# Shared expert by two tiles with the weights stationary, and eleven passes in place of twelve for the second product

### What does this kernel compute?

```python
def ffn(x, gate_w, w1, w2, w3, sw1, sw2, sw3, expert_bias):
    xf = x.reshape(T, dim)                                   # 8192 x 512
    scores = softmax(xf @ gate_w)
    _, sel = top_k(scores + expert_bias[None, :], 2)
    top_scores = take_along_axis(scores, sel, axis=1)
    ...
    routed_in = xf[token_idx] * top_scores_sorted[:, None]   # sorted by expert
    h = silu(ragged_dot(routed_in, w1, counts)) * ragged_dot(routed_in, w3, counts)
    routed_out = ragged_dot(h, w2, counts)
    out = silu(xf @ sw1) * (xf @ sw3) @ sw2                  # the shared expert
    return out.at[token_idx].add(routed_out)
x = layernorm(x + ffn(x, ...))
```

### What does the change do?

- In the shared stages two tiles are worked on together. For `up` a block of 128 columns of the weights is now the stationary operand and the turned x of two tiles (256 columns) streams, so that h comes out turned, and its transposes fall away. The hidden width 448 is three blocks of 128 and one of 64; the last blocks of `w1` and `w3` share one stationary operand (`w_both`, 64 columns of each). For two tiles `up` is 7 x 12 = 84 matmuls.
- In `down` of both the shared and the routed experts h lies in rows of 128, 128, 128 and 64, and the last 64 rows put the rounded part and the rest one above the other, which makes two passes of three: 11 matmuls for 12. The weights are loaded to match, by 16 or 17 smaller transfers for an expert.
- ScalarE and VectorE work by four blocks of 256 columns for two tiles; root and normalisation stand between the blocks, and the addition of x and the moments behind the split of the next x. Rings of buffers change with it, and GpSimd's gathers run further ahead.

```diff
+    def expert_core(st, name, w_both):
...
+        def up(pe, n, w):
+            pe.wait_ge(s["xlo"], GT * n + GT)
+            for b in range(KC):
+                pe.wait_ge(s["h"], KC * n + b + 1)
+                for m in range(2 if b < LAST else 1):
+                    for c in range(KC):
+                        for i, (x, part) in enumerate(((xh, 0), (xh, 1), (xl, 0))):
+                            lhs = w(slice(0, P), part, m * W3 + c * F + b * P, P) if b < LAST else w_both[:, part, c, :]
+                            mm = nc.tensor.matmul(psum[:, b, m * GW:(m + 1) * GW], lhs, x[:, c, :],
+                                                  start=(c == 0 and i == 0), stop=(c == KC - 1 and i == 2))
+                mm.then_inc(s["up"], 1)
+        def down(pe, n, r, w):
+            pe.wait_ge(s["hlo"], KC * n + KC)
+            for t in range(GT):
+                pe.wait_ge(s["y"], GT * n + t + 1)
+                cols = slice(t * P, (t + 1) * P)
+                passes = [(a[:, r, b, cols], slice(0, P), part, b) for b in range(LAST)
+                          for a, part in ((hh, 0), (hh, 1), (hl, 0))]
+                passes += [(hh[:, r, LAST, cols], slice(0, P), 0, LAST), (hh[0:HP, r, LAST, cols], slice(0, HP), 1, LAST)]
...
+        def silu(act, n, b):
+            act.wait_ge(s["up"], KC * n + b + 1)
...
+        def split_h(act, n, r, b):
+            act.wait_ge(s["h"], KC * n + KC + b + 1)
...
+        def gated(dve, n, b):
+            dve.wait_ge(s["silu"], KC * n + b + 1)
...
+        def rest_h(dve, n, r, b):
+            dve.wait_ge(s["hhi"], KC * n + b + 1)
...
     def expert_tiles(st, name, n_tiles, block, xin, ybuf, score_of, weights_of, s_ld, s_used, s_y, s_st):
...
             def down(t, w):
-                pe.wait_ge(s["hlo"], t + 1)
+                pe.wait_ge(s["hlo"], 2 * t + 2)
                 pe.wait_ge(s_y, t + 1)
-                for k in range(KC):
-                    for n, (a, part) in enumerate(((hh, 0), (hh, 1), (hl, 0))):
-                        mm = nc.tensor.matmul(psum[:, YB, :], a[:, k, :], w(FP, part, W2 + k * HID, HID),
-                                              start=(k == 0 and n == 0), stop=(k == KC - 1 and n == 2))
+                passes = [(a[:, k, :], P, part, k) for k in range(LAST) for a, part in ((hh, 0), (hh, 1), (hl, 0))]
+                passes += [(hh[:, LAST, :], P, 0, LAST), (hh[0:HP, LAST, :], HP, 1, LAST)]
+                for n, (a, rows, part, k) in enumerate(passes):
+                    mm = nc.tensor.matmul(psum[:, YB, :], a, w(rows, part, W2 + k * HID, HID),
+                                          start=(n == 0), stop=(n == len(passes) - 1))
...
             def shared_stage(name, tiles, late):
...
+                        turn(0)
+                        for g in range(NG_):
+                            up(pe, g, w)
+                            if g + 1 < NG_:
+                                turn(g + 1)
+                            if g >= 1:
+                                down(pe, g - 1, (g - 1) % 2, w)
+                        down(pe, NG_ - 1, (NG_ - 1) % 2, w)
...
+                        for g in range(NG_):
+                            for b in range(KC):
+                                silu(act, g, b)
+                                split_h(act, g, g % 2, b)
+                                if b == 1 and late and g >= 2:
+                                    for k in group(g - 2):
+                                        root(k)
+                            if g + 1 < NG_:
+                                for t in range(GT):
+                                    split_x(act, g + 1, t)
...
+                        for g in range(NG_):
+                            for b in range(KC):
+                                gated(dve, g, b)
+                                rest_h(dve, g, g % 2, b)
+                                if b == 2 and late and g >= 2:
+                                    for k in group(g - 2):
+                                        normalise(k)
+                            if g + 1 < NG_:
+                                for t in range(GT):
+                                    rest_x(dve, g + 1, t)
+                            if g >= 1:
+                                for k in group(g - 1):
+                                    add_x1(k)
+                                if late:
+                                    for k in group(g - 1):
+                                        moments(k)
```

More of the change, by code:

```diff
@@ L39, in build @@
     FP = F // KC
+    GT = 2
+    GW = GT * P
     W3, W2, WW = KC * F, 2 * KC * F, 2 * KC * F + KC * HID
@@ L887, in _, with expert_weights @@
                 keep_logits(NT - 1)
+    def expert_weights(eng, wbuf, w_dram, dst, src, s):
+        for part in range(2):
+            eng.dma_start(wbuf[:, ds(dst + part * WW, W2)].bitcast(f32), w_dram[part, :, ds(src, W2)]).then_inc(s, 16)
+            pieces = [(b, 0, b * P) for b in range(KC)]
+            if part == 0:
+                pieces.append((KC - 1, P // 2, (KC - 1) * P))
+            for b, p, f in pieces:
+                end = f + (P if b < KC - 1 else P // 2)
+                while f < end:
+                    c, q = f // FP, f % FP
+                    n = min(end - f, FP - q)
+                    eng.dma_start(wbuf[p:p + n, ds(dst + part * WW + W2 + b * HID, HID)].bitcast(f32),
+                                  w_dram[part, q:q + n, ds(src + W2 + c * HID, HID)]).then_inc(s, 16)
+                    f, p = f + n, p + n
@@ new lines, in build, with turn_x, split_x, rest_x @@
+    LW = 16 * 17
+    def expert_core(st, name, w_both):
+        xh = sb(st, name + "_xh", [P, KC, GW], f32r)
+        xl = sb(st, name + "_xl", [P, KC, GW], f32r)
+        gact = sb(st, name + "_g", [P, GW])
+        h = sb(st, name + "_h", [P, 2, GW])
+        hh = sb(st, name + "_hh", [P, 2, KC, GW], f32r)
+        hl = sb(st, name + "_hl", [P, 2, KC - 1, GW], f32r)
+        names = ("used", "xhi", "xlo", "up", "silu", "h", "hhi", "hlo", "dn", "y")
+        s = {m: sem(st, f"{name}_{m}") for m in names}
+        XB, YB = KC, KC + GT
+        HP = P // 2
+        LAST = KC - 1
+        def turn_x(pe, x, t):
+            for c in range(KC):
+                mm = nc.tensor.transpose(psum[:, XB + t, c * P:(c + 1) * P], x[:, c * P:(c + 1) * P], ident[:, :])
+            mm.then_inc(s["used"], 1)
+        def up(pe, n, w):
[3 more added lines that the diff above has]
+                for m in range(2 if b < LAST else 1):
+                    for c in range(KC):
+                        for i, (x, part) in enumerate(((xh, 0), (xh, 1), (xl, 0))):
[11 more added lines that the diff above has]
+                passes += [(hh[:, r, LAST, cols], slice(0, P), 0, LAST), (hh[0:HP, r, LAST, cols], slice(0, HP), 1, LAST)]
+                for i, (a, rows, part, b) in enumerate(passes):
+                    mm = nc.tensor.matmul(psum[:, YB + t, :], a, w(rows, part, W2 + b * HID, HID),
+                                          start=(i == 0), stop=(i == len(passes) - 1))
+                mm.then_inc(s["dn"], 1)
+        def split_x(act, n, t):
+            act.wait_ge(s["used"], GT * n + t + 1)
+            nc.scalar.activation(xh[:, :, t * P:(t + 1) * P], psum[:, XB + t, :].rearrange("p (c n) -> p c n", n=P),
+                                 ACT.Copy).then_inc(s["xhi"], 1)
+        def silu(act, n, b):
+            act.wait_ge(s["up"], KC * n + b + 1)
+            out, rows = (gact[:, :], slice(0, P)) if b < LAST else (gact[0:HP, :], slice(HP, P))
+            nc.scalar.activation(out, psum[rows, b, 0:GW], ACT.Silu).then_inc(s["silu"], 1)
+        def split_h(act, n, r, b):
+            act.wait_ge(s["h"], KC * n + KC + b + 1)
+            rows = slice(0, P) if b < LAST else slice(0, HP)
+            nc.scalar.activation(hh[rows, r, b, :], h[rows, b % 2, :], ACT.Copy).then_inc(s["hhi"], 1)
+        def rest_x(dve, n, t):
+            dve.wait_ge(s["xhi"], GT * n + t + 1)
+            nc.vector.tensor_tensor(xl[:, :, t * P:(t + 1) * P], psum[:, XB + t, :].rearrange("p (c n) -> p c n", n=P),
+                                    xh[:, :, t * P:(t + 1) * P].bitcast(f32), ALU.subtract).then_inc(s["xlo"], 1)
+        def gated(dve, n, b):
+            dve.wait_ge(s["silu"], KC * n + b + 1)
+            if KC * n + b >= 2:
+                dve.wait_ge(s["hlo"], KC * n + b - 1)
+            if b < LAST:
+                nc.vector.tensor_tensor(h[:, b % 2, :], psum[:, b, GW:2 * GW], gact[:, :], ALU.mult).then_inc(s["h"], 1)
+            else:
+                nc.vector.tensor_tensor(h[0:HP, b % 2, :], psum[0:HP, b, 0:GW], gact[0:HP, :], ALU.mult).then_inc(s["h"], 1)
+        def rest_h(dve, n, r, b):
+            dve.wait_ge(s["hhi"], KC * n + b + 1)
+            if b < LAST:
+                nc.vector.tensor_tensor(hl[:, r, b, :], h[:, b % 2, :], hh[:, r, b, :].bitcast(f32), ALU.subtract
+                                        ).then_inc(s["hlo"], 1)
+            else:
```

(150 more changed lines are left out.)

79 lines of the change are left out of this document (33 added, 46 removed).

### Where does the old version spend its time?

The page is one execution under the profiler, slowest core; times in us unless marked ns, Lnnn a source line. Parts: engine busy times, 40 slices in busy tenths (PEclk is TensorE's granted clock), DMA queues, the critical chain, the costliest instruction groups (busy, mean ns, idle before and its releaser), DMA issues. The chain is left out here.

```text
span 4783.1 us, 74380 instructions
## 1 busy us (share of the span) xinstructions
PE 4383.3 (92%) x25547; PEld 2627.2 (55%) x25637; DVE 2587.2 (54%) x4264; ACT 1949.3 (41%) x3508; POOL 1942.4 (41%) x1367
## 2 busy tenths in 40 slices
PE   6776889999999999999998995989999999998999
PEld 5652223333333333333333554868888888877888
DVE  4336777778786888788772554312222222212777
ACT  1113446666665666666663111112222222222554
POOL 0003456666676677666673002621111111111555
PEclk9887889999999999999999997999999999999999
DMA  4454212233132332232213445221113211134555
GB/s 163 165 168 109 78 46 69 75 101 90 57 89 76 98 86 76 64 99 71 62 55 98 167 165 192 61 100 58 61 57 110 105 58 61 57 137 170 179 183 171
DMA packets 237609, 488.31 MB, mean 102 GB/s; under 512 B 27901, under 2 KB 97406, under 8 KB 233934
## 3 DMA queue, kind: packets, MB, share of 16 engines
q1 hardware_dynamic: 187698, 323.44, 19.2%
q0 software_dynamic: 49696, 161.96, 13.0%
HBM read 303.60 MB, written 181.18 MB: 101 GB/s over the span
## 5 line engine op out<-in xcount | busy, mean ns | idle before, releaser
L707 DVE TENSOR_REDUCE mparts<-psum 128x1 f32<-128x512 f32 (+2 forms) x2176 | 1347.8, 681 | 476.7 <-PE psum L584 282.6
L464 POOL TENSOR_TENSOR both<-probs 128x1024 f32<-128x1024 f32 x512 | 1218.2, 2400 | 745.4 <-ACT probs L656 744.5
L656 ACT ACTIVATE probs<-psum 128x512 f32<-128x512 f32 x2176 | 1187.9, 595 | 791.3 <-PE psum L557 588.8
L557 PE MATMUL psum<-qs,ks 97*128 97x512 f32 x2176 | 875.8, 475 | 15.7 <-DMA qs<-mrow 8.8
L557 PEld LDWEIGHTS psum<-qs,ks 97*128 97x128 f32 x2176 | 353.1, 194 | 708.2 <-ACT probs L656 562.5
L921 PE MATMUL psum<-wbuf,e_xh 128*128 x2176 | 641.5, 376 | 42.6 <-issue 41.1
L600 PE MATMUL psum<-probs,vs 128*32 128x512 f32 x4352 | 602.7, 627 | 1.8 <-ACT o_t L671 1.6
L921 PEld LDWEIGHTS psum<-wbuf,e_xh 128*128 128x128 f32 x2176 | 406.0, 190 | 99.8 <-issue 60.1
L1000 DVE SCALAR_TENSOR_TENSOR e_h<-psum,rlist,e_g 128x448 f32<-128x448 f32 x136 | 93.0, 684 | 675.9 <-ACT e_g L962 675.9
L1540 POOL COPY idx<-rlist 128x1 int32 x136 | 24.8, 183 | 956.0 <-PE psum L912 952.1
L584 PE MATMUL psum<-km,qm 32*128 32x512 f32 (+2 forms) x2816 | 289.8, 439 | 126.1 <-DVE mparts L707 109.9
(11 more groups left out here) (183 smaller groups left out, 5402.9 us busy)
## 6 DMA issues: line engine op xcount, KB each, us to landing
wbuf<-w_dram SPq DMA_DIRECT2D x20, 2816.0 KB, 13.1
qs<-q_dram POOLq DMA_DIRECT2D x96, 512.0 KB, 7.0
r_dram<-y SPq DMA_DIRECT2D x136, 256.0 KB, 2.0
raw<-in_w_all SPq DMA_DIRECT2D x64, 396.0 KB, 4.0
w_dram<-whi SPq DMA_DIRECT2D x64, 396.0 KB, 2.4
w_dram<-wlo SPq DMA_DIRECT2D x64, 396.0 KB, 3.2
xt<-in_x_t POOLq DMA_DIRECT2D x16, 1024.0 KB, 7.3
q_dram<-qhi SPq DMA_DIRECT2D x64, 256.0 KB, 2.1
```

The lines of the kernel that those rows point to most:

```text
L464: pool.tensor_tensor(both[:, k % 2, u:u + 2, :], probs[:, a % RING, u:u + 2, :], probs[:, b % RING, u:u + 2, :], ALU.add).then_inc(s_both, 1)
L557: mm = nc.tensor.matmul(o, ks[batch(g) % 2][:, j * P:(j + 1) * P], qs[r][:, u * HG:(u + 1) * HG, column(g):column(g) + P], start=True, sto ...
L656: nc.scalar.activation(probs[:, p % RING, u, :], psum[:, score_bank(n), :], ACT.Exp, scale=SCALE).then_inc(s_ex, 1)
L707: nc.vector.reduce_max(mparts[:, g % MB, j, h:h + n, c], psum[:, max_bank(j), :].rearrange("p (h w) -> p h w", w=w), axis=AX.X).then_inc(s ...
```

### How fast was the old version?

| what | value |
|---|---|
| time, median of 3 (lowest to highest) | 4787.49 us (4785.18 to 4787.62) |
| profiled execution: its time, its span | 4784.89 us, 4783.1 us |
| TensorE (PE) matmul busy, whole span | 4383.3 us (92%) |
| VectorE (DVE), ScalarE (ACT), GpSimd (POOL) busy | 2587.2, 1949.3, 1942.4 us |
| routed stage, 3200 to 3600 us: PE busy | 393.36 of 400 us |
| last stage, 4500 to 4784 us: PE, DVE, ACT, POOL busy | 272.55, 204.82, 139.82, 152.15 of 284 us |
| granted TensorE clock in those two stretches | 1.00 and 0.99 of full speed |
| first shared matmul to last | 2942.6 to 4766.0 us (both shared stages) |
| GpSimd's 128 scatters of the lists (L1334) | 2938.7 to 3125.5 us |
| PE busy, 3090 to 3110 and 3110 to 3130 us | 20.00 and 9.73 of 20 us |
| first transpose of the routed stage (L912) | 3137.3 us |

### What did the forecast say?

TensorE was taken to bound both expert stages before, VectorE and ScalarE to slow the changed last shared stage. Routed -31 us and shared +20 us summed to -11 us: 4776 us, range 4735 to 4825.

### Did it help?

New time over old: 1.0087, so slower.

The changed kernel takes 4827.08 us (median of 4 runs, 4824.93 to 4829.10), the kernel before 4787.56 us beside it: ratio 1.0087, 95% interval 1.0073 to 1.0102. It is 0.9% slower.

| stretch | before | after | difference |
|---|---|---|---|
| start to the first transpose of the routed stage | 3137.3 us | 3134.9 us | -2.4 |
| from there to the start of its last second product | to 4386.5: 1249.2 | to 4392.8: 1257.9 | +8.7 |
| from there to the end (last shared stage) | 396.6 | 430.4 | +33.8 |

What follows compares the result with a forecast made beforehand.

Steps and rivals of the forecast that it cites:

- 18.5 us a pair: Last shared stage: expected length for two tiles after the change, 1.5 us above before, about 30 us over 20 pairs.
- 14 us of VectorE: Last shared stage: VectorE's own work for two tiles, with 256-column instructions at 0.4 us.
- 2 of waiting between the engines: Last shared stage: four blocks going silu, gate, split, rest in turn between two engines add about 2 us.
- 3 for the loads: Last shared stage: the root between blocks 1 and 2 puts two 1.28 us table loads in the chain, about 3 us.
- 20 us longer: Last shared stage as a whole: about 30 us more for the pairs, with 10 less for filling and draining.
- the 10 us taken back: Last shared stage: filling and draining by pairs, with first pairs that carry no norms, taken as 10 us less.
- TensorE is full there: Routed stage: TensorE bounds it, so one pass of twelve saved in each of 136 tiles gives 31 us.
- 0.226 us: Second product: time of one down pass in a run of them, taken as the saving per routed tile.
- 16.1 us: Shared stage, TensorE alone: about 16.1 us for two tiles against 17.0 before.
- 0.7 off for the second product: Shared stage, TensorE alone: down was to fall by 0.7 us for two tiles.
- 0.125 predicted: Shared stage's up products: a 256-column pass should take about 0.125 us, hence 10.5 us against 9.9 for two tiles.
- the early tiles gain nothing: The early 20 shared tiles gain nothing, since GpSimd's scatter of the lists, to 3125.5 us, ends after TensorE's work.

### Why was the prediction wrong?

It said 4776 us (4735 to 4825), a little faster; measured were 4827 us, 0.9% slower. Of the 51 us between the two, 40 lie in the routed stage (8.7 us more in place of 31 less) and 14 in the last stage (34 us more in place of 20).

- **The main cause of the measured outcome is the last shared stage**, 34 us longer (430.4 us for 396.6), because VectorE and ScalarE set its pace: 18.6 us a pair of tiles, where two tiles took 17.0 before. The loads of the function tables in that chain are the larger part: with a plain copy for the square root, which needs no tables, the stage took 401.3 us and the kernel 4797.8 us (ratio 1.0037 where the change has 1.0087), and with root and normalisation moved behind the split of the next x, 408.5 and 4800.4 us.
- **That mechanism had been predicted, with 18.5 us a pair, and the nearness of the number is in part luck.** The terms given for a pair, 14 us of VectorE, 2 of waiting between the engines and 3 for the loads, add up to 19, not 18.5. Without the loads the pair took 17.1 us, so they were worth 1.5 and the rest 17.1, where 16 had been given. In the run without loads a VectorE subtraction of 1.99 us, beside an addition on GpSimd, stood in their place.
- **The stage as a whole was put at 20 us longer; the term that was off is the 10 us taken back** for filling, draining and the lighter first pairs. The first two pairs took 15.3 and 13.7 us (split of x at 4400.25 to 4429.22) where the first four tiles before took 33.3 (4394.06 to 4427.37), which gave back 4.3 us, and the drain took more than that: from the start of TensorE's last second-product pass to the end it is now 14.8 us (4808.4 to 4823.2) and was 9.5 (4773.6 to 4783.1).
- The Trainium skill, "ScalarE: Activation LUTs", section "What ACT_TABLE_LOAD costs", gives about 1283 ns for a load and 1380 ns more for a drain. This trace agrees on the load, 1.28 us; two loads with the roots between them took 2.9 us in all, with no such drain in it.
- **The step that failed is "TensorE is full there"**: one pass fewer in each of 136 routed tiles was to give 31 us, and gave nothing. A routed tile took 8.92 us before and 8.92 after, in the mean of short and long ones (8.7 and 9.1 in turn). TensorE's busy share of 98% hid that its matmuls were not the limit. The limit was a chain: up products, silu, gate, then TensorE's own sequencer, which waited for h and only then read the next tile's table entries: 2.3 us from h to the next up products in the long tiles, 1.9 in the short. The second product ran in the shadow of that chain. With the reads ahead of the wait the kernel before, otherwise untouched, fell to 4737.0 us (ratio 0.9909) and 8.58 us a tile: there was the time that the change looked for.
- **The price of the pass was mis-sized too.** The saved pass was put at 0.226 us. But the eleventh stands on 64 rows, and its weight load does not overlap the 128-row matmul before it, so that eleven passes took 2.94 us where twelve took 2.88. On all 128 rows they took 2.64, which moved the time not at all (4826.7 us) as long as the chain bound, and by 33 us, from 4797.3 to 4764.5, once the reads stood ahead. For the shared pair, TensorE alone was put at 16.1 us with 0.7 off for the second product; two passes fewer at 0.226 are 0.45, and the two with 64 rows cost about 0.3 each on top. An estimate of what TensorE needs is 16.8 us: without table loads a pair took 17.1, and TensorE waited 4.0 us in 260, 15 pairs.
- The Trainium skill, "TensorE: Matmul & The Clock Gate", section "The mechanism", lists weight loads as overlapping running matmuls only where the row groups differ; its text also names the background weight buffer as a target that lets a load go ahead. In this trace loads of 128 rows behind matmuls of 128 rows did overlap, which the list's "only" does not allow for, and the load of 64 rows behind 128 waited, 0.37 us; the measurement decides.
- The weights stationary with 256 columns cost what was forecast: three passes in 0.36 us, 0.12 each for 0.125 predicted. That the early tiles gain nothing held as well: TensorE ended its early part sooner and then waited 25.0 us for the first routed rows, before it was 16.2.
- Not foreseen: the weights in 17 transfers an expert. At three short experts TensorE waited 28.1 us where it had waited 20.8, nearly all of the 8.7 us that the routed stage lost. This is read from the traces and was not tried by itself. Over the three tiles concerned, from the start of one gate on VectorE (the product that makes h) to the next, the six kernels with 17 or 18 transfers took 60.2 to 64.6 us in all, and the two with 2 transfers 53.8 and 54.9.

### What carries over to other kernels?

A busy share near 100% on TensorE, here 98%, does not say that its matmuls set the time: follow one tile from the end of one product to the start of the next, the sequencer's own reads and waits included, and see whether the work to be saved is in that chain. Register and table reads belong ahead of a wait for another engine's result, not behind it. And when two engines alternate over small blocks, what either does between the blocks can lengthen every step: here two table loads of 1.28 us took 1.5 us of a pair of 18.6.

### What did the hardware show that was not expected?

- A 64-row pass behind 128-row ones cost about 0.3 us more than a full-height one: eleven took 2.94 us and 2.64, with 0.37 us of idle before the load of the 64 rows and 0.25 before the next.
- A read of a table entry by TensorE's sequencer took 0.30 us and the register work behind it 0.15. There are three such reads for a tile, two of them between h and the next up products.
- A VectorE subtraction of 256 columns between two SBUF tiles takes 0.43 us, but some took 2.0 (the one at 4630.50 above; mean of 42: 809 ns), with GpSimd's addition running in the same time (4630.91 to 4632.21). Of the 66 in the last stage, the 52 without such an addition beside them took 0.42 to 0.43 us and the 14 with one 1.25 to 2.25. Here it lay beside the table loads; without them it stands in the chain (1.99 us at 4563.75 in the run without table loads).
